# Two attention layers with a mixture of experts: the softmax of the rotary half runs one unit further ahead

## What was changed

In the rotary half the scores, exponentials and normalising of unit n+2 stand in step n, where those of unit n+1 stood. A third slot holds probabilities. Query n+3 is projected in step n. The scores of unit 1 and the projection and rotation of query 2 are finished in step -1, step 30 has no scores, and the units from 32 on are scored one step ahead, as before. Key projections of the rotary half come one step earlier from the third group on, and the jobs that split weights into halves come one step earlier too.

```diff
-            return [("VT", 0), ("Qrope", 1), ("Vx", 0)]
+            return [("VT", 0), ("Qrope", 1), ("Vx", 0), ("Qrope", 2)]
         v, c1, found = n + 2, n // 4 + 1, []
-        if v < HALF:
-            found.append(("Qrope", v))
-        elif v < UNITS:
+        if v + 1 < HALF:
+            found.append(("Qrope", v + 1))
+        elif HALF <= v < UNITS:
             found += [("Q", v), ("K", v)]
         if c1 < HALF // 4:
-            if n % 4 < 3:
-                found.append([("Krope", c1), ("VT", c1), ("Vx", c1)][n % 4])
+            if n % 4 in (1, 2):
+                found.append([("VT", c1), ("Vx", c1)][n % 4 - 1])
+            if n == 0:
+                found.append(("Krope", 1))
+            if n % 4 == 3 and c1 + 1 < HALF // 4:
+                found.append(("Krope", c1 + 1))
...
+    def query_of(n):
+
+        return [ch for ch in chunks_of(n) if ch[0] == "Qrope"]
+
+    def behind_attend(n):
+
+        return [ch for ch in chunks_of(n) if ch[0] not in ("Qrope", "XN")]
+
+    def scored_in(n):
+
+        return n + 2 if n + 2 < HALF else n + 1 if HALF <= n + 1 < UNITS else None
...
+        slot_of = lambda u: u % 3 if u < HALF else u % 2
+
+        def pr(u, first, last):
+
+            return (p2_t[:, first:last] if slot_of(u) == 2 else
+                    p_t[:, slot_of(u) * P_COLS + first:slot_of(u) * P_COLS + last])
+
...
                 if n == -1:
                     normalise(n, it, range(TB - 1))
+                    q_sin(n, it, 2)
                     normal_power()
+                    for i in range(TB):
+                        pool.wait_ge(r_done, TB + i + 1)
+                        piece = pr(1, P_OFF[i], P_OFF[i] + (i + 1) * P)
+                        pool.tensor_scalar(piece, piece, rinv[:, slot_of(1), i:i + 1], 1.0,
+                                           ALU.mult, ALU.mult).then_inc(p_norm, 1)
+                    q_lo(n, it, 2)
...
                         project(("Qrope", 2), it)
                         turn_xr(1)
+                        scores(1, 0, it)
+                        scores(1, 1, it)
                         for c in range(2):
                             turn_probs(0, c, it)
+                        scores(1, 2, it)
+                        scores(1, 3, it)
                     return
                 nxt = n + 1 < UNITS
                 rotary = n + 2 < HALF
-                if rotary and n:
-                    project(chs[0], it)
-                if nxt:
-                    scores(n + 1, 0, it)
-                    scores(n + 1, 1, it)
+                u = scored_in(n)
+                for ch in query_of(n):
+                    project(ch, it)
+                if u is not None:
+                    scores(u, 0, it)
+                    scores(u, 1, it)
...
                 turn_probs(n, 2, it)
-                scores(n + 1, 2, it)
-                scores(n + 1, 3, it)
+                scores(u, 2, it)
+                scores(u, 3, it)
...
                 attend(n, it)
-                for ch in chs[1:2]:
+                for ch in behind_attend(n):
                     project(ch, it)
                 turn_probs(n + 1, 0, it)
                 turn_probs(n + 1, 1, it)
```

More of the change, by code:

```diff
@@ L124, in over_from @@
     def over_from(n):
-        return chunks_of(n - 1)[2:] if 0 < n <= UNITS else []
+        if n - 1 + 2 < HALF:
+            return [ch for ch in chunks_of(n - 1) if ch[0] == "XN"] if n > 0 else []
+        return chunks_of(n - 1)[2:] if n <= UNITS else []
     def outs_of(n):
@@ L140, in ring_of @@
         if n + 2 < HALF:
-            return own[:1] + over_from(n) + out + [("Z", n)] + own[1:]
+            return query_of(n) + over_from(n) + out + [("Z", n)] + behind_attend(n)
         g = [guests_of(n, slot) for slot in range(7)]
@@ L166, in behind, with keys_projected, keys_rotated @@
         return [ch for ch in chunks_of(at) if ch[0] == kind] if at >= 0 else []
+    def keys_projected(n):
+        return behind(n, 1, "Krope")
+    def keys_rotated(n):
+        return [("Krope", 1)] if n == 1 else [ch for ch in behind(n, 2, "Krope") if ch[1] > 1]
     def jobs_of(n):
@@ L176, in jobs_of @@
             found.append(("O0", a))
-        if s == (1 if 0 < a < HALF // GS else 2):
+        if s == (1 if a < HALF // GS else 2):
             found.append(("O1", a))
-        if s == (3 if a + 1 <= HALF // GS else 4) and a + 1 < UNITS // GS:
+        if s == (2 if a + 1 < HALF // GS else 3 if a + 1 == HALF // GS else 4) and a + 1 < UNITS // GS:
             found.append(("KV", a + 1))
-        if 4 <= s < 8 and a + 1 < UNITS // GS:
+        if a + 1 < HALF // GS and 3 <= s < 7:
+            found.append((f"Q{s - 3}", a + 1))
+        elif a + 1 >= HALF // GS and 4 <= s < 8 and a + 1 < UNITS // GS:
             found += [(f"Q{q}", a + 1) for q in range(4) if s - 4 == (1 if (a, q) == (HALF // GS, 2) else q)]
@@ L252, in attention_pair_moe_kernel @@
         be_t = sb("bias_e", E)
-        nmax_t = sb("neg_max", 2 * TB)
-        sum_t = sb("row_sum", 2 * TB)
-        inv_t = sb("inv_sum", 2 * TB)
+        nmax_t = sb("neg_max", 3 * TB)
+        sum_t = sb("row_sum", 3 * TB)
+        inv_t = sb("inv_sum", 3 * TB)
         stats_t = sb("ln_stats", NT * 6)
@@ L732, in normalise @@
             def normalise(n, it, tiles=range(TB)):
-                if -1 <= n < UNITS - 1 and n not in ACT_NORMS:
-                    u = n + 1
+                u = 0 if n == -1 else scored_in(n)
+                if u is not None and n not in ACT_NORMS:
                     for i in tiles:
                         until_apart(pool, r_done, TB * u + i + 1, it, TB * GS)
-                        piece = pr[:, u % 2, P_OFF[i]:P_OFF[i] + (i + 1) * P]
-                        pool.tensor_scalar(piece, piece, rinv[:, u % 2, i:i + 1], 1.0,
+                        piece = pr(u, P_OFF[i], P_OFF[i] + (i + 1) * P)
+                        pool.tensor_scalar(piece, piece, rinv[:, slot_of(u), i:i + 1], 1.0,
                                            ALU.mult, ALU.mult).then_inc(p_norm, 1)
@@ L829, in scatter_y, with q_sin, q_lo @@
                                         in_=yb[:, r % 2, j, :], in_offset=None, compute_op=ALU.add).then_inc(y_out[j], 16)
-            def q_sin(n, it):
+            def q_sin(n, it, only=None):
                 for kind, v, *_ in chunks_of(n):
-                    if kind == "Qrope":
+                    if kind == "Qrope" and only in (None, v):
                         until(pool, sw_done[kind], v + 1, it, ROT_W[kind])
                         pool.tensor_tensor(swapped[kind], swapped[kind], sinT, ALU.mult).then_inc(rp_sin[kind], 1)
-            def q_lo(n, it):
+            def q_lo(n, it, only=None):
                 for kind, v, *_ in chunks_of(n):
-                    if kind == "Qrope":
+                    if kind == "Qrope" and only in (None, v):
                         until(pool, rp_hi[kind], v + 1, it, ROT_W[kind])
@@ L1158, in step @@
                 if n < 0:
-                    for ch in chs:
+                    for ch in chs[:3]:
                         project(ch, it)
@@ L1286, in exp @@
                 until(act, s_free, TB * u + i + 3, it, TB * GS)
-                piece = pr[:, u % 2, P_OFF[i]:P_OFF[i] + (i + 1) * P]
-                act.activation(piece, piece, ACT.Exp, bias=nmax[:, u % 2, i:i + 1], scale=-1.0,
-                               accum_out=rsum[:, u % 2, i:i + 1]).then_inc(e_done, 1)
+                piece = pr(u, P_OFF[i], P_OFF[i] + (i + 1) * P)
+                act.activation(piece, piece, ACT.Exp, bias=nmax[:, slot_of(u), i:i + 1], scale=-1.0,
+                               accum_out=rsum[:, slot_of(u), i:i + 1]).then_inc(e_done, 1)
             def normalise(n, tiles):
@@ L1295, in normalise @@
                         act.wait_ge(r_done, TB * (n + 1) + i + 1)
-                        piece = pr[:, (n + 1) % 2, P_OFF[i]:P_OFF[i] + (i + 1) * P]
-                        act.activation(piece, piece, ACT.Identity, scale=rinv[:, (n + 1) % 2, i:i + 1]).then_inc(p_norm, 1)
+                        piece = pr(n + 1, P_OFF[i], P_OFF[i] + (i + 1) * P)
+                        act.activation(piece, piece, ACT.Identity, scale=rinv[:, slot_of(n + 1), i:i + 1]).then_inc(p_norm, 1)
             def probs_hi(u, c, it):
@@ L1437, in step @@
                     normalise(n, (TB - 1,))
+                    chunk_a(q2, it)
                     turned(xrT, 1, KD, (bank["ob"], bank["zb"]), L1)
+                    exp(1, 0, it)
+                    exp(1, 1, it)
                     probs_hi(0, 0, it)
                     probs_hi(0, 1, it)
+                    exp(1, 2, it)
+                    chunk_b(q2, it)
+                    exp(1, 3, it)
                     return
@@ L1443, in step @@
                 rotary = n + 2 < HALF
+                u = scored_in(n)
                 if not rotary:
-                    if nxt:
-                        exp(n + 1, 0, it)
+                    if u is not None:
+                        exp(u, 0, it)
```

(95 more changed lines are left out.)

29 lines of the change are left out of this document (14 added, 15 removed).

## The program it belongs to

```python
x = L0_attn_x                                   # (2, 512, 256)
xn = _layernorm(x, axis=-1)
x = x + _L0_attn_ref(xn, ...) + _L0_ffn_ref(xn, ...)

# the rotary attention inside _L0_ffn_ref
x = rmsnorm(hidden_states, ln1_w)
q = (x @ wq).reshape(B, S, HQ, D).transpose(0, 2, 1, 3)    # HQ = 16
k = (x @ wk).reshape(B, S, HKV, D).transpose(0, 2, 1, 3)   # HKV = 4
v = (x @ wv).reshape(B, S, HKV, D).transpose(0, 2, 1, 3)
q = q * cos + rotate_half(q) * sin
k = k * cos + rotate_half(k) * sin
scores = jnp.einsum('bhqd,bhkd->bhqk', q, k) / jnp.sqrt(jnp.float32(D))
scores = jnp.where(causal, scores, jnp.float32(-1000000000.0))
attn = jax.nn.softmax(scores, axis=-1)
o = jnp.einsum('bhqk,bhkd->bhqd', attn, v).transpose(0, 2, 1, 3).reshape(B, S, HQ * D)
x = resid + o @ wo
...                                              # then the experts
```

## Where the time went without the edit

| what | value |
|---|---|
| median of 3 runs | 752.23 us (750.59 to 755.12) |
| span of the profiled execution | 749.6 us |
| PE busy | 731.4 us, 98% |
| DVE, ACT, POOL busy | 572.2, 514.3, 491.7 us |
| granted TensorE clock | 1.00 in every stretch read |
| PE busy in 0 to 40 us | 33.06 us |
| PE busy in 40 to 80 us | 38.15 us |
| PE busy in 200 to 240 us | 39.87 us |

### Its profile

One profiled execution on the slowest core, in us unless ns is written; L12 is line 12 of the kernel. 1 busy time (PEld: TensorE's weight loads), 2 busy tenths in 40 slices (PEclk: granted clock), 3 DMA queues, 4 the chain that ended last, 5 costly groups with the idle time before them and its releaser, 6 DMA issues.

```text
span 749.6 us, 14683 instructions
## 1 busy us (share of the span) xinstructions
PE 731.4 (98%) x4700; PEld 657.1 (88%) x4700; DVE 572.2 (76%) x1732; ACT 514.3 (69%) x1274; POOL 491.7 (66%) x559
## 2 busy tenths in 40 slices
PE   7889999999999999999999998999999999999997
PEld 4779898888888888899888897999999998999996
DVE  6888979797978887776788675677767766777675
ACT  4777777787777876677547666666667666676762
POOL 5767777777767776436486755557565865766555
PEclk9999999999999999999999999999999999999999
DMA  6001000000111399100111534476877877567735
GB/s 200 17 7 36 15 22 15 21 17 21 42 31 29 113 310 270 35 15 16 43 29 51 150 124 126 101 171 158 212 182 170 197 180 165 143 150 168 152 36 168
DMA packets 102724, 76.99 MB, mean 103 GB/s; under 512 B 6950, under 2 KB 101498, under 8 KB 102650
## 3 DMA queue, kind: packets, MB, share of 16 engines
q1 hardware_dynamic: 91890, 63.41, 29.6%
q0 software_dynamic: 10608, 12.61, 10.5%
q10 hardware_dynamic: 152, 0.06, 0.1%
HBM read 51.36 MB, written 24.69 MB: 101 GB/s over the span
## 4 chain that ended last, share of the span: by engine, by line
PE 69%; DVE 10%; ACT 8%; POOL 5%; DMA 4%; issue 3%; ACTq 0%; DVEq 0%; POOLq 0%
PE j L943 20%; PE zb L943 10%; PE ob L943 10%; PE s L943 9%; PE t L1102 8%; POOL probs L739 4%; DMA moe_sum_dram<-late,slot_tokens 3%; DVE probs L1601 2%; PE j L1047 2%; ACT probs L1288 2%; DVE probsT L1616 2%; DVE rope_sum L1648 1%; PE s L1084 1%; PE zb L1047 1%; PE ob L1047 1%
## 5 line engine op out<-in xcount | busy, mean ns | idle before, releaser
L739 POOL TENSOR_SCALAR probs<-probs,inv_sum 128x256 f32<-128x256 f32 (+1 forms) x235 | 143.4, 625 | 136.2 <-DVE inv_sum L1607 130.5
L1288 ACT ACTIVATE probs<-probs,neg_max 128x128 f32<-128x128 f32 (+3 forms) x256 | 143.1, 559 | 99.7 <-DVE neg_max L1601 97.6
L943 PE MATMUL s<-k_heads,q_heads 128*128 128x256 f32 (+2 forms) x576 | 137.8, 360 | 1.2 <-DVE neg_max L1601 1.0
L1601 DVE CUSTOM_DVE_ANT_0 probs<-s,mask 128x128 f32<-128x128 f32 (+3 forms) x256 | 120.4, 484 | 15.9 <-PE s L943 10.1
L828 POOL DMA_INDIRECT moe_sum_dram<-late,slot_tokens x63 | 103.0, 1635 | 26.1 <-ACT late L1376 14.1
L1616 DVE TENSOR_TENSOR probsT<-t,probsT 128x384 fp32r<-128x384 f32 x191 | 100.6, 547 | 15.1 <-ACT probsT L1303 14.8
L1303 ACT ACTIVATE probsT<-t 128x384 fp32r<-128x384 f32 x191 | 90.1, 489 | 18.3 <-PE t L1102 18.0
L1102 PE MATMUL t<-ident,probs 128*128 128x128 f32 x638 | 94.4, 275 | 3.4 <-POOL probs L739 1.7
L943 PEld LDWEIGHTS s<-k_heads,q_heads 128*128 128x128 f32 x576 | 90.7, 189 | 6.0 <-DVE neg_max L1601 2.1
L1102 PEld LDWEIGHTS t<-ident,probs 128*128 128x128 f32 x638 | 72.9, 141 | 11.6 <-POOL probs L739 7.7
L943 PE MATMUL zb<-probsT,v_heads 128*128 128x512 f32 (+2 forms) x351 | 69.2, 341 | 1.4 <-DVE probsT L1616 0.6
(11 more groups left out here) (295 smaller groups left out, 1656.5 us busy)
## 6 DMA issues: line engine op xcount, KB each, us to landing
x_slots_dram<-mask SPq DMA_DIRECT2D x1, 8480.0 KB, 40.0
late<-x_slots_dram SPq DMA_DIRECT2D x32, 265.0 KB, 4.6
late<-in_L_ffn_weg_dram SPq DMA_DIRECT2D x63, 128.0 KB
late<-in_L_ffn_weu_dram SPq DMA_DIRECT2D x63, 128.0 KB
late<-in_L_ffn_wed_dram SPq DMA_DIRECT2D x63, 128.0 KB
moe_sum_dram<-mask SPq DMA_DIRECT2D x2, 1152.0 KB, 7.1
raw_qk<-in_L_ffn_wq_dram SPq DMA_DIRECT2D x16, 128.0 KB, 2.5
raw_o<-in_L_ffn_wo_dram SPq DMA_DIRECT2D x8, 256.0 KB, 2.7
```

Of the source, the lines that this page charges most:

```text
L739: pool.tensor_scalar(piece, piece, rinv[:, u % 2, i:i + 1], 1.0, ALU.mult, ALU.mult).then_inc(p_norm, 1)
L943: m = pe.matmul(dst, lhs(a), rhs(b), start=first and i == 0, stop=last_ and i == 2, skip_group_check=skip)
L1288: act.activation(piece, piece, ACT.Exp, bias=nmax[:, u % 2, i:i + 1], scale=-1.0, accum_out=rsum[:, u % 2, i:i + 1]).then_inc(e_done, 1)
L1601: ve.tensor_tensor_reduce(pr[:, u % 2, P_OFF[i]:P_OFF[i] + width], bS[i % 2][:, 0:width], mask_t[:, S - width:S], INV_SCALE, BIG, ALU.add, ...
```

## Measured

The edit cost 1.5% of the run time.

The kernel after the change takes 764.88 us (median of 6 runs, 760.61 to 765.78) where the one before takes 751.94 us (6 runs, 750.59 to 755.12): a ratio of 1.0147, 95% interval 1.0127 to 1.0166. It is slower by 12.9 us. The forecast was 749.7 us.

What follows compares the result with a forecast made beforehand. TensorE was taken as the limit where the change acts, busy 39.72 of 40 us. Terms: -4.3 (waits removed) + 2.6 (new start wait) - 0.8 (mask wait) = -2.5 us, giving 749.7 us, range 745.5 to 755.

Steps and rivals of the forecast that it cites:

- No new wait arises in the steady part: Rotary steady part: every engine's work and the query's one-unit lead over its scores stay the same, so 0 us added.
- The 4.3 us that the further unit of lead was to give back: Rotary steady part: transposes' weight loads stop waiting for POOL's normalising; 4.3 us of 7.2 us comes back.
- 60% of what the weight loads waited: Transposes' weight loads, 40 to 330 us: 60% of their 7.2 us wait for POOL estimated as real loss, 4.3 us.
- The start: Before the first attend: unit 2's scores, due at 30.9 us, wait about 2.6 us for POOL's low half of query 2.
- The 0.8 us expected back from a wait for a mask: At the start: of the present 1.02 us wait for unit 1's mask, 0.8 us goes away.
- The strongest way to slower: Only 1.7 us returns; pile-up on DVE, ACT and POOL before first attend costs 6 us: 756.5 us; slower by over 0.5%, 0.16.
- 1.7 us of gain: In the slower case: only the matmuls' visible idle from 40 to 330 us, 1.7 us, comes back.

## Looking back

### Why the prediction was wrong

The main cause: the change gave the probabilities a further unit of time, but left the query, which gets no more time, behind their work in the queues, and TensorE waits for the query. The forecast was 2.5 us faster, the kernel is 12.9 us slower. Of that, 10.5 us arise up to the last rotary unit: 6.2 us at the start and 4.3 us in the steady part (traces compared at the same matmul of each unit, less the work that only stands earlier). With the query put ahead of part of the softmax, at the start and in the steps that hold a key's product, the kernel took 757.24 us instead of 764.88 us, and the 10.5 us became 4.2 us.

1. **"No new wait arises in the steady part", since the query keeps its lead of one unit over its scores: this step failed.** The lead counted in units stayed, the lead in time did not. After the change the scores waited six times for the low half of a query, 4.9 us on the matmuls between 60 and 345 us, where no such wait stood before; the weight loads of the same scores waited 7.3 us, with no releaser named. On the timeline of the kernel after the change one such step reads so: the query is projected at 72.30 us, but VectorE takes its product last, at 78.81 us, behind the key's product (77.81), and POOL makes its low half behind the last two normalisings, until 82.32 us.

```profile
72.30 1.63 PE L984 MATMUL j<-xrT,w_qk 128*128 128x512 f32 x6
...
77.81 0.69 DVE L1703 TENSOR_TENSOR rope_sum<-j,rope 128x512 f32<-128x512 f32 x1 [0.17 <-ACT rope_swapped L1375]
...
78.81 0.67 DVE L1703 TENSOR_TENSOR rope_sum<-j,rope 128x512 f32<-128x512 f32 x1
78.98 1.85 POOL L773 TENSOR_SCALAR probs<-probs,inv_sum 128x384 f32<-128x384 f32 x2 [1.41 <-DVE inv_sum L1662]
...
80.91 1.41 POOL L877 TENSOR_TENSOR q_heads<-rope_sum,q_heads 128x384 fp32r<-128x384 f32 x1
...
82.47 0.46 PE L1125 MATMUL s<-k_first,rope_sum 128*128 128x128 f32 x2 [1.02 <-POOL q_heads L877]
```

   In the kernel before, the same chain of a step with a key's product ended at 80.91 us and the score came at 81.79 us: under a microsecond to spare. From the projection of this query to that of the next PE took 10.23 us there (70.08 to 80.31) and 7.51 us after the change (72.30 to 79.81). In the kernel before, the step in which VectorE has the key's product also held a value projection; after the change it is a step from which the key's own projection, 1.40 us of PE time, was moved out, and none stands in its place. With the query put ahead in these steps alone the waits fell from 4.9 to 0.3 us and the kernel took 760.87 us, 4.0 us less. With the key's projections put back instead, waits of about 0.5 us instead of 0.8 stood one step later and the steady part lost 2.5 us instead of 4.3, though the median stayed (764.49 us).

2. **The 4.3 us that the further unit of lead was to give back: the mechanism was right, the gain is not there.** The transposes' waits for normalising are gone from the trace (7.2 us on the weight loads from 40 to 330 us before). Yet even with the query's waits mended the steady part is 1.3 us longer than before, not 4.3 us shorter: over 60 to 345 us the weight loads wait 8.2 us where they waited 6.2 us, now for masks and banks and, with no releaser named, at the scores that need the query. The step that failed is the pricing of that wait: 60% of what the weight loads waited was taken for time that comes back, argued from one case. The likely reason, not tested by itself: in a stretch where PE is busy 39.72 of 40 us and VectorE 34.50 of 40, removing the wait that ends last lets the next one end last. No run measured how much of the 7.2 us was real loss, nor whether the 1.3 us come from the third slot, from the weight splitting that the change put a step earlier, or from these waits.

3. **The start: the right wait, far too small.** It was forecast that unit 2's first scores would wait for POOL's low half of query 2, at a net cost of 1.8 us; the start lost 6.2 us. The forecast let PE arrive at 30.9 us and took POOL's end from the trace before, 33.43 us. PE arrived at 29.45 us, and POOL ended at 34.83 us: moving work moved both ends. The wait was 5.5 us instead of 2.6. The 0.8 us expected back from a wait for a mask did not come; it is 1.02 us in both traces. With the query's low half put ahead of unit 1's normalising on POOL, and its high half ahead of the last two exponentials on ACT, the wait was 2.29 us, the start 3.0 us shorter, and the kernel took 760.1 us, 4.8 us less.

4. **Not in the forecast at all: the clock.** PE did nothing from 29.45 to 34.98 us; the granted clock fell to 0.50 between 32 and 33 us (1.2 GHz instead of 2.4), and the longest group of scores behind the wait took 2.59 us. With matmuls of constants put into the wait the clock stayed at 1.00, the same group took 1.49 us and the start was 1.2 us shorter, which is the price of the low clock; the kernel took 763.34 us, 1.5 us less, within the spread of its runs. The Trainium skill, on its page "TensorE: Matmul & The Clock Gate" under "What's actually happening", calls the low level the array's default, which activity lifts; these two traces agree, as the clock fell with PE idle and didn't with it filled; other executions, below, don't all follow it.

5. **The strongest way to slower** named the pile-up before the first attend, 6 us, and the time 756.5 us. The start did cost 6.2 us. It still missed the time by 8.4 us: it had no loss in the steady part, where 4.3 us went, kept 1.7 us of gain, and had nothing behind the rotary half.

What stays open: 12.9 us less 10.5 us, about 2.4 us, arises behind the rotary half, where the change alters no order of work. The profiled execution loses 3.0 us there at the full clock, with more small waits of PE on ACT and VectorE than before; other kernels with the same order there lose 2.5 us with a low clock in it, or 0.6 us, or none. The fastest runs of the two kernels, 760.61 and 750.59 us, differ by 10.0 us, about what the rotary half loses, so that the rest seems to come and go from execution to execution. Why it comes more often after the change isn't shown. Nor was the query put ahead in the kernel before, so that what the new order would be worth there isn't measured.

### What to carry to other kernels

When a pipeline stage gets more lead, put its work behind what got none and is waited for, in every engine's queue; and count the lead in microseconds of the step in which the work stands, since moving 1.4 us of TensorE work out of a step shortens every other engine's time in it. For work moved ahead of the first useful step, work out both ends of the new wait from the new order, not from the old timeline, and add the clock if the engine will stand still for several microseconds. A reorder is to be kept to the steps that need it: with the query put ahead in every rotary step, seven key projections waited 9.1 us for a bank whose drain had become late, and the kernel took 768.98 us, more than without the reorder.

### What the runs showed of the hardware that was not expected

The same idle time does not always bring the clock down. In every kernel here PE stands still for 2.9 to 3.4 us before the experts' first gather lands. After the change it was 3.33 us and the clock stayed at 1.00; in the kernel with the query put ahead at the start only, it was 3.36 us, the clock was 0.50 for several microseconds, and that execution lost 2.8 us there. The timeline of each, and the clock in two stretches of the second, are:

```profile
474.49 0.63 PE L1069 MATMUL j<-ident,late 128*128 128x128 f32 x4 [3.33 <-DMA late<-x_slots_dram]
```

```profile
470.82 1.09 PE L1069 MATMUL j<-ident,late 128*128 128x128 f32 x4 [3.36 <-DMA late<-x_slots_dram]
```

```profile
472.00:474.00 2.00, 2.00 (x6) 1.52 (x6) 0.24 (x2) 1.27 (x4) 0.00 (x0) 0.50 0.78 227
...
478.00:480.00 2.00, 2.00 (x18) 1.96 (x17) 0.93 (x4) 1.42 (x4) 0.00 (x0) 1.00 0.01 2
```

Likewise a wait of 2.29 us at the start was followed by 0.50 in that kernel, and by 1.00 in the one that also has the query put ahead in the key steps, with the same order of work around it. There the low clock cost only 0.4 us: from the scores behind the wait to the attend's last matmul PE took 6.00 us with it (31.18 to 37.18) and 5.60 us without (31.66 to 37.26), since without it PE waited 1.14 us ahead of the attend.

```profile
35.60 1.82 PE L990 MATMUL zb<-probsT,v_heads 128*128 128x512 f32 x9 [1.14 <-issue]
```

A low clock costs less where PE would wait for others anyway.

The clock also fell where the trace shows no idle PE at all. In the same kernel with the query put ahead in both places it was low for a while from 362 us on, with PE busy in all 5 us of the slice, and the execution fell back by 1.6 us between units 35 and 44. The kernel with the key projections put back shows the same from 367 us on; the kernels before and after the change do not.

```profile
360.00:365.00 5.00, 5.00 (x27) 4.40 (x27) 2.28 (x7) 0.98 (x4) 4.06 (x8) 0.72 0.35 105
```
